# First attention: value transposes moved to step 4, score products ahead of the projection in steps 0 to 2, output weights split one unit earlier

## The diff under test

The value transposes go from the end of step 3 to the early turn of step 4, and the split of their result on VectorE from the end of step 3 to the front of step 4; the first six products of q0 then run in the late turn of step 4 and the last six in the early turn of step 5 (before: 4, 4 and 4). In steps 0, 1 and 2 the scores go in front of the early turn. On GpSimd the denominators' spread goes from step 2 to step 1, in front of two candidates. The split of the output weights into high and low halves goes from steps 0 and 1 of unit b = 1 to step 7 of unit b = 0.

```diff
--- before.py
+++ after.py
@@ -140,6 +140,7 @@
 STEPS = 2 * GQ
 UNITS = B * NKV
 NBLOCK = 3
+SCORES_FIRST = (0, 1, 2)
 COLS = {"q0": 0, "kv": P, "q1": 2 * P}
 WFIRST = 2 * P
 CANDS = LUT // 2
@@ -373,10 +374,14 @@
                     pe.wait_ge(spread_done, 2 * u)
                     transpose_spread()
                 if st == 4 and this:
-                    pe.wait_ge(v_done, u + 2)
-                    project("q0", b + 1, 0, 4)
+                    if before:
+                        pe.wait_ge(o_norm, 2 * u)
+                    else:
+                        pe.wait_ge(rope_in, NBLOCK * u + 4)
+                    stand(s, pe)
+                    transpose_v()
                 if st == 5 and this:
-                    project("q0", b + 1, 8, 12)
+                    project("q0", b + 1, 6, 12)
                 if st in (6, 7) and before:
                     if this:
                         pe.wait_ge(x_added, QT * (u - 1) + (1 if st == 6 else 3))
@@ -389,15 +394,9 @@
                     project("q1", b, 6, 12)
                 if st == 1 and this:
                     project("kv", b + 1, 4, 8)
-                if st == 3 and this:
-                    if before:
-                        pe.wait_ge(o_norm, 2 * u)
-                    else:
-                        pe.wait_ge(rope_in, NBLOCK * u + 4)
-                    stand(s, pe)
-                    transpose_v()
                 if st == 4 and this:
-                    project("q0", b + 1, 4, 8)
+                    pe.wait_ge(v_done, u + 2)
+                    project("q0", b + 1, 0, 6)
                 if st == 5 and before:
                     if this:
                         pe.wait_ge(rope_in, NBLOCK * u + 5)
@@ -478,8 +477,10 @@
                     late = this if st >= 3 else before
                     if late:
                         transposes(g, b, st, before)
+                    if this and st in SCORES_FIRST:
+                        scores(g, b, st, before)
                     early_turn(g, b, st, before, this)
-                    if this:
+                    if this and st not in SCORES_FIRST:
                         scores(g, b, st, before)
                     late_turn(g, b, st, before, this)
                     if late:
@@ -569,13 +570,12 @@
                         candidate(u, 0)
                         put_candidate(b, 0)
                         rope_rest(NBLOCK * u + 2, full)
+                    if st == 1 and before:
+                        spread_out(2 * u - 1)
+                    if st == 1 and this:
                         for i in (1, 2):
                             candidate(u, i)
                             put_candidate(b, i)
-                        if b == 1:
-                            weight_rest(3 * g + 2, raw_o, wo[0][:], wo[1][:])
-                    if st == 2 and before:
-                        spread_out(2 * u - 1)
                     if st == 2 and this and b == B - 1:
                         weight_rest(3 * g + 4, raw_w[:, :, W_REST], wq[0][:, :, W_REST], wq[1][:, :, W_REST])
                     if st == 3 and this:
@@ -604,6 +604,8 @@
                     if st == 7 and this:
                         candidate(u, 7)
                         put_candidate(b, 7)
+                        if b == 0:
+                            weight_rest(3 * g + 2, raw_o, wo[0][:], wo[1][:])
 
             pool.wait_ge(const_in, 16 * 5)
             weight_rest(1, raw_w, wq[0][:], wq[1][:])
@@ -726,9 +728,9 @@
                         rope_split(NBLOCK * u + 3, half)
                     if st == 6:
                         rope_split(NBLOCK * u + 4, full)
-                    if st == 0 and b == 1:
+                    if st == 7 and b == 0:
                         if before:
-                            act.wait_ge(out_m, QT * (u - 1))
+                            act.wait_ge(out_m, QT * u)
                         weight_split(2 * g + 2, raw_o, wo[0][:])
                     if st == 5 and b == 2:
                         act.wait_ge(rope_m, NBLOCK * u + 5)
@@ -825,6 +827,8 @@
                 for st in range(STEPS):
                     if st % 2 and (this if st >= 5 else before):
                         add_halves(g, b, st)
+                    if st == 4 and this:
+                        v_split(u + 1, (b + 1) % 2)
                     if this if st >= 3 else before:
                         for i in range(2):
                             dve.wait_ge(t_hi, 2 * (STEPS * u + st - 3) + 1 + i)
@@ -847,8 +851,6 @@
                         reciprocals(2 * u - 1)
                     if st == 5 and this:
                         reciprocals(2 * u)
-                    if st == 3 and this:
-                        v_split(u + 1, (b + 1) % 2)
                     if st == 5 and before:
                         add_output(u - 1, b - 1, 0, s.M[:] if this else s.S[:, 0, :])
                     if st == 6 and before:
```

## The program it belongs to

```python
def _L0_attn_ref(x, W_qkv, W_out, s):
    proj = x @ W_qkv
    q, k, v = jnp.split(proj, (NQ * HD, (NQ + NKV) * HD), axis=-1)
    ...
    q = _apply_rope(q.reshape(B, L, NKV, QM, HD), ...)
    k = _apply_rope(k.reshape(B, L, NKV, HD), ...)
    attn = jnp.einsum('bqhmd,bkhd->bhmqk', q, k) * sm_scale
    mask = (q_pos >= k_pos) & (q_pos < k_pos + SW)
    attn = jnp.where(mask, -jnp.inf, attn)
    w = jax.nn.softmax(jnp.concatenate([attn, sink], axis=-1), axis=-1)[..., :-1]
    out = jnp.einsum('bhmqk,bkhd->bqhmd', w, v).reshape(B, L, NQ * HD)
    return out @ W_out
```

## Baseline

| | before |
|---|---|
| median of 3 runs | 2719.86 us (2717.29 to 2723.45) |
| profiled execution | 2723.83 us, span 2722.0 us |
| TensorE busy, whole span | 2468.7 us (91%) |
| VectorE / ScalarE / GpSimd busy, whole span | 73% / 58% / 46% |
| TensorE busy from 60 to 1360 us | 1216.52 of 1300 us |
| VectorE / ScalarE / GpSimd busy from 60 to 1360 us | 1107.89 / 958.12 / 889.52 us |
| granted TensorE clock from 60 to 1360 us | 0.99 |

### One profiled run, no edit

One profiled execution on the slowest core, in us unless ns is written; L12 is line 12 of the kernel. 1 busy time (PEld: TensorE's weight loads), 2 busy tenths in 40 slices (PEclk: granted clock), 3 DMA queues, 4 the chain that ended last, 5 costly groups with the idle time before them and its releaser, 6 DMA issues. The chain is left out here.

```text
span 2722.0 us, 37511 instructions
## 1 busy us (share of the span) xinstructions
PE 2468.7 (91%) x12364; PEld 1927.8 (71%) x12364; DVE 1982.7 (73%) x3273; ACT 1567.5 (58%) x3725; POOL 1254.2 (46%) x1109
## 2 busy tenths in 40 slices
PE   4899999999999999999986899997899998799997
PEld 3677777777777777777765667775677786688886
DVE  2788888888888888888875877776576766434544
ACT  2777777777777777777763333333575664432331
POOL 2676767767677676676762210100121121345443
PEclk7999999999999999999997999998999999899999
DMA  3222222222222221222212222211422331200000
GB/s 111 63 51 59 63 55 63 51 59 64 53 63 51 59 67 51 63 51 59 67 43 105 83 74 65 69 52 62 102 62 55 70 70 24 70 24 16 15 1 31
DMA packets 109899, 157.79 MB, mean 58 GB/s; under 512 B 15120, under 2 KB 55568, under 8 KB 109200
## 3 DMA queue, kind: packets, MB, share of 16 engines
q1 hardware_dynamic: 109712, 155.47, 21.4%
HBM read 59.86 MB, written 19.01 MB: 29 GB/s over the span
## 5 line engine op out<-in xcount | busy, mean ns | idle before, releaser
L784 DVE TENSOR_REDUCE b_mx<-S 128x2 f32<-128x1024 f32 x256 | 312.6, 1221 | 88.9 <-PE S L440 87.7
L831 DVE TENSOR_TENSOR b_pT_lo<-T,b_pT_hi 128x512 fp32r<-128x512 f32 x512 | 329.6, 684 | 64.3 <-ACT b_pT_hi L708 61.4
L677 ACT ACTIVATE b_probs<-S,b_nm 128x512 f32<-128x512 f32 x512 | 350.7, 699 | 0.0
L708 ACT CAST b_pT_hi<-T 128x512 fp32r<-128x512 f32 x512 | 274.8, 588 | 42.9 <-PE T L454 39.2
L454 PE MATMUL T<-ident,b_probs 128*128 128x128 f32 x2048 | 270.6, 276 | 18.0 <-ACT b_probs L677 18.0
L454 PEld LDWEIGHTS T<-ident,b_probs 128*128 128x128 f32 x2048 | 239.3, 141 | 62.4 <-ACT b_probs L677 32.4
L471 PE MATMUL O<-b_pT_hi,b_v 128*128 128x512 f32 x512 | 213.7, 417 | 9.5 <-DVE b_pT_lo L831 9.4
L506 POOL TENSOR_TENSOR b_rope_x<-b_rope_x,b_cos 128x512 f32<-128x512 f32 (+1 forms) x98 | 161.0, 1643 | 127.5 <-DVE b_rope_s L812 127.4
L471 PE MATMUL O<-b_pT_lo,b_v 128*128 128x512 f32 x512 | 202.0, 395 | 0.0
L440 PE MATMUL S<-b_kl,b_qs 128*128 128x512 f32 x512 | 183.7, 440 | 0.0
L329 PE MATMUL M<-xT_hi,b_wq_hi 128*128 128x512 f32 x392 | 166.0, 423 | 16.4 <-POOL b_wq_lo L557 11.7
(11 more groups left out here) (255 smaller groups left out, 7182.9 us busy)
## 6 DMA issues: line engine op xcount, KB each, us to landing
b_qs<-b_rope_h SPq DMA_DIRECT2D x130, 128.0 KB, 2.3
b_qs<-b_rope_l SPq DMA_DIRECT2D x130, 128.0 KB, 2.3
d_q_raw<-in_w_ternary SPq DMA_DIRECT2D x96, 128.0 KB, 2.2
b_idx<-in_idx SPq DMA_DIRECT2D x33, 260.0 KB, 2.7
b_kh<-b_rope_h SPq DMA_DIRECT2D x66, 128.0 KB, 2.3
b_kl<-b_rope_l SPq DMA_DIRECT2D x66, 128.0 KB, 2.3
w<-b_wsel SPq DMA_DIRECT2D x32, 260.0 KB, 2.0
e_kh<-e_hi SPq DMA_DIRECT2D x64, 128.0 KB, 2.4
```

Source lines behind the costliest of these rows:

```text
L677: last = nc.scalar.activation(probs[:, h % 2, t, :], s.S[:, 2 * ((st - 1) % 2) + i, :], ACT.Exp, bias=nm[:, h % 2, t:t + 1], scale=SCALE, ...
L708: nc.scalar.copy(pT[0][:, i, :], s.T[:, i, :]).then_inc(t_hi, 1)
L784: nc.vector.reduce_max(mx[:, st % 2, :], s.S[:, 2 * (st % 2):2 * (st % 2) + 2, :], AX.X).then_inc(mx_done, 1)
L831: nc.vector.tensor_tensor(pT[1][:, i, :], s.T[:, i, :], pT[0][:, i, :].bitcast(F32), ALU.subtract).then_inc(t_lo, 1)
```

## On the chip

Faster: a run takes 1.2% less time than it did.

| | before | after |
|---|---|---|
| median | 2720.18 us (2717.29 to 2723.45, 4 runs) | 2688.91 us (2681.85 to 2689.59, 4 runs) |
| ratio | | 0.9878, 95% interval 0.9861 to 0.9895 |
| profiled execution | span 2722.0 us | 2681.85 us, span 2680.1 us |
| the 30 units 1 to 30 of the first attention, profiled | 1270.4 us | 1236.3 us |

The kernel is 1.2% faster, 31 us by the medians. The two profiled executions lie further apart, 42 us in span, as that of the kernel before was above its median and that of the changed kernel the fastest of its four; 34 us of the 42 lie in the 30 units. The later stages wait for the same things as before, their largest wait 19.6 us against 19.5.

What follows compares the result with a forecast made beforehand. TensorE, busy 1216.52 of 1300 us, was taken to set the first attention's pace; -13 - 4 - 35 + 10 + 9 = -33 us, plus unsized q0 and clock effects, gave about 2685 us, 8 times in 10 between 2658 and 2710.

Steps and rivals of the forecast that it cites:

- The wait of the value transposes: Step 3, first attention: TensorE's wait for VectorE to read M, 35.3 us in 27 waits, hidden behind step 4's transposes, -35 us.
- 10 of them coming back: Step 3: value products come up sooner and wait for the probabilities' low halves, 0.3 us a unit, +10 us.
- either way: Whole kernel: some effect of the q0 products and the clock, faster or slower, given no size.
- The units b = 1, -13 us and some 4 more: Eight units b = 1: the wait for the late spread goes entirely, -13 us; its slowed transposes gain some -4 us.
- The 4 us: Units b = 1: the spread's transposes, slowed to 1.03 us behind the wait, gain a few more us, say 4.
- The scores in front, +6 to 13 us: Step 2: the copy out of M, ahead of the exponentials, slips 0.2 to 0.4 us, 6 to 13 us over 32 units.
- The feared slip of the exponentials by a whole score block: Step 2, strongest way to end slower: exponentials slip about 1.1 us in 32 units, +35 us; part of the 2738 us case.
- the feared wait of q0 for the split of the values: Step 4, same 2738 us case: the values' split gives q0 a wait equal to the first, leaving only -17 us.

## Review

### Why the prediction was right, and where it was not

The kernel is faster mainly because the value transposes no longer stop TensorE in step 3 until VectorE has read M. Put back alone into step 3 (with the places of q0's products, which go with them), they raised the time by 0.83% (2712.5 us; the ratio to the kernel before 0.9961 instead of 0.9878), and moved alone in the kernel before they lowered it by 0.84% (2698.9 us, ratio 0.9916): 23 us both ways. The rest is the split of the output weights: put back alone into unit b = 1 it cost 0.56% (2704.6 us, ratio 0.9934), and together with the spread's old place 0.49% (2703.5 us, ratio 0.9927), 13 to 15 us. The scores in front give nothing: with them put back the kernel took 2683.4 us (ratio 0.9852).

In the profiled executions the parts add up. The 30 units 1 to 30 took 1270.4 us before, 1249.4 with the values alone moved, 1234.0 with the spread and the weights moved as well, and 1236.3 with the scores in front too: -21.0, -15.4 and +2.3 us.

**The forecast of 2685 us.** It came out at 2688.9, inside the range of 2658 to 2710. The terms added up to -33 us; measured are -31 by the medians and -33 by the ratio of 0.9878. That the sum is so close is in part luck, since two errors in it cancel, as the next paragraph shows.

**The wait of the value transposes, forecast as -35 us with 10 of them coming back.** The wait is gone from the table (35.3 us in 27 waits before, none after), and 25 us forecast stand against 23 measured. But about twice as much came back as forecast: in a plain unit (b = 0 or 2) the wait was 1.24 us, and with the values alone moved the unit became only 0.6 us shorter (41.43 to 40.8 us), so that 0.6 us a unit is lost again and not 0.3. What made up for it is the clock in the units b = 3, some 5 us, which the forecast had left open "either way" (the last paragraph of this section).

The way in which part of the wait comes back was only half right. The forecast saw it as value products of step 3 waiting for the low halves; with the values alone moved these waits grew from 5.5 to 9.1 us in all, by 4 us and not 10. More than that is lost in step 4. The weight loads of q0 wait there some 0.25 us for the split of the values (5.3 us in 21 waits with the whole change). Without the scores in front TensorE also comes to step 4 before ScalarE has the rope of the next keys behind it: that step takes 5.12 us with the value move alone, against 4.95 with the whole change. The transposes of step 3 start when the exponentials are done, before and after, so what is gained behind them counts only up to the next point at which TensorE has to wait for a slower engine.

**The units b = 1, -13 us and some 4 more.** The size was right: with the spread and the weights put back these units took 2.1 us more in the median, 14 us in all by the traces, and 13 by the times. One step that failed is the reason given, that the split moves away "and the spread moves ahead of two candidates besides", as if either freed the spread. With the spread ahead and the split in its old place, the wait for the spread was gone, step 3 was as short as with the change (3.82 us), and step 4 took 7.09 us and not 4.95: the 3.35 us of the split then stood in front of the keys' rope, for which ScalarE waited 3.27 us, and behind it the value products. With the split moved and the spread in its old place, all units were as in the changed kernel (2689.3 us, ratio 0.9882). So the two moves do not add, and only that of the weights counts: with the split in this stretch GpSimd comes late to one consumer or the other, and taking up the spread earlier only hands the delay to the next in line.

The 4 us were read from a single unit. The spread's transposes took 1.03 to 1.09 us in three of the eight units, those in which the granted clock had fallen, and 0.63 us in the other five: 1.3 us in all. The fall also slowed the scores behind them and made step 3 about 1 us longer in each of the three (7.5 to 7.6 us against 6.5), some 3 us. So this term was near by its number and not by its reading.

**The scores in front, +6 to 13 us.** The mechanism was there: with the scores in front ScalarE's copy of kv out of M waits 0.53 us for TensorE, the transposes of step 3 wait 0.90 us instead of 0.51, and step 2 takes 5.10 instead of 4.70 us. The size for the whole was too large in the trace: of the 0.40 us a unit, 0.26 us are had again in steps 4 and 5, where ScalarE waits for GpSimd's rope, which does not move with TensorE. That leaves 0.1 us in a plain unit, some 3 us in 32. The times give 7 us between the kernels with and without, but their intervals overlap; that the order costs anything is likely and not shown. VectorE's waits for scores did halve, from 84.9 us in the kernel before to 42.6 us (63.3 us with the scores alone put back), and nothing came of it: VectorE's shuffle for the rope then waited longer for that same copy out of M, 33.5 us against 8.1 with the scores alone put back. The feared slip of the exponentials by a whole score block, 1.1 us a unit, was 0.4 us, and the feared wait of q0 for the split of the values, as large as the old one, was 5.3 us in weight loads.

**What the forecast left without a size: the clock in the units b = 3.** These units gained 1.3 us on the mean, not 0.45 as plain ones, 8.9 us in seven units. Before, step 3 had its longest waits for VectorE in them, 1.65 to 1.67 us. Four of the seven units took 42.1 us and three 43.7. In those three the granted clock fell from 1.00 to the lower of its two levels, 1.2 GHz (0.68 from 715 to 717 us and 0.50 from 717 to 719 us in the unit shown), right behind that wait, and step 4 took 6.33 to 6.36 us instead of 4.75:

```profile
714.07 0.43 PE L335 MATMUL M<-ident,b_rope_x 64*128 64x64 f32 x4 [1.65 <-DVE b_o L802]
...
715.47 1.64 PE L454 MATMUL T<-ident,b_probs 128*128 128x128 f32 x8
...
716.76 0.78 PE L329 MATMUL M<-xT_hi,b_wq_hi 128*128 128x512 f32 x1
```

In the profiled executions of the changed kernel and of all five kernels that have the value transposes in step 4, the 30 units hold no such unit b = 3 (41.5 to 41.6 us each); with the transposes put back into step 3 one of the seven was slow again (43.7 us against 42.1, granted clock 0.81 in step 4). So 3 times 1.6 us, some 5 of the 34 us, are clock that the wait had cost, and the other units b = 3 gained 0.6 us, little more than plain ones. Why the clock fell in three of seven units with the same wait is not shown.

### What to carry to other kernels

Where several engines each run a fixed order, a wait is best removed by giving the waiting work a place behind work that is there anyway. Then count what comes back: the gain of a step ends at the next point where the fast engine must meet a slow one, so add up whole units from the trace and not the waits. Before an operation is moved to free another on the same engine, ask what stands behind it next; if the engine has too much in that stretch, as GpSimd had here, moving work out of the stretch helps, and changing the order in it hands the delay on. A shorter wait on an engine (VectorE's for scores halved) is no gain when the next wait in its order grows instead. And before the median of many like units is read, look whether they are alike: here three of seven had lost 1.6 us to a lower clock behind the very wait that was to be removed.

### What the runs showed of the hardware

Where the weight split on GpSimd and the predicated copy on VectorE ran at the same time, one of the two took longer. The split on GpSimd (two inputs of 128x1024) took 2.37 us when it had started 0.36 us before a shuffle on VectorE, and the predicated copy behind that shuffle then took 2.54 us in place of some 0.73 (1.97 to 2.54 us over the eight units of that kernel, the one with the spread and the weights put back); where the shuffle had started first, in the kernel with the weights alone put back, the same split took 3.35 us (3.33 to 3.36 over its eight units) and the predicated copy 0.73. The Trainium skill, "SBUF — State Buffer", section "Who interferes with whom", says that a VectorE instruction with two SBUF inputs contends with a GpSimd instruction that reads SBUF, and on who has to wait: "Issue order, not op shape, decides who blocks." The first case agrees: the split had started 0.99 us before the copy, and the copy grew. In the second the predicated copy started 0.40 us behind the split (785.87 against 785.47) and the split was still the one that grew, which the order of the starts shown by the trace does not explain. That SBUF is what the two contend for is the page's account; no run here tests it by itself.

The predicated copy of that second case, in the kernel with the weight split alone put back:

```profile
785.25 0.72 DVE L814 STREAM_SHUFFLE b_rope_s<-b_rope_x 64x512 f32<-64x512 f32 x1
785.47 3.35 POOL L558 TENSOR_TENSOR b_wo_lo<-b_raw,b_wo_hi 128x1024 fp32r<-128x1024 f32 x1
...
785.87 0.73 DVE L781 COPY_PREDICATED b_four<-b_bit,b_odd 128x520 f32<-128x520 uint16 x1
```

Waits of one to two microseconds were followed by a lower TensorE clock in some units and not in others. In the kernel before, the granted clock was 0.58 from 797 to 801 us, mostly the lower of the two levels (1.2 GHz), in a unit b = 1 in which TensorE had just waited 0.51 and 1.84 us, and 1.00 from 793 to 797 us; from 776 to 780 us in the changed kernel, the same steps of such a unit, it was 1.00. A pair of score products took 1.20 us at the lower level (L433 at 798.27) and 0.71 us at the higher one (L433 at 839.69), so a short wait there cost more than itself: about 1 us more in step 3 of three units b = 1, and 1.6 us in step 4 of three units b = 3. In the other units with the same waits (1.85 us in two units b = 1, 1.65 to 1.67 us in four units b = 3) the clock stayed at 1.00.
